# The first FFN layer's bias, relu and fp8 cast and the sum of squares on other engines, with new call orders

### What is the reference?

```python
# x: [16, 96, 96, 96] f32, K = 3, V = 512 prototypes, tokens t = 16 x 9216 x 96
x = x + conv(ln_c(x), w_mask, w_i1, b_i1, w_i2, b_i2, w_l1, b_l1, w_l2, b_l2, w_conv)
#   conv, for each 3x3 patch: y = cosine of its 9 columns (96 channels) with all 512 prototypes;
#   argmax over (prototype, column); a mix of that column and that prototype, with its 9
#   similarities, through three small dense layers (leaky relu, tanh, relu), l2 and w_conv
t = tokens(x)
u = (t - mean(t)) / sqrt(var(t) + 1e-5)
q8(v)  = v rounded to fp8 (5 exponent bits, 2 mantissa bits); q16 the same with 5 and 10 bits
h = relu(q16(q16(q8(u) @ q8(W1).T) + q8(b1)))            # 96 -> 384
t = t + q16(q16(q8(h) @ q8(W2).T) + q8(b2))              # 384 -> 96
```

### Which lines change?

Bias and relu of the hidden layer move from VectorE to ScalarE, which now writes all of `h16` from `y16` in three operations. The cast to fp8 moves from three ScalarE operations to one transfer, issued by GpSimd, that reads the whole `h16` and writes `h8`. ScalarE squares t in one operation into `t_sq`, and VectorE sums it per column in one operation at the start of the next slot. `y16` and `h16` lose their padding. The call orders of the four engines are new. Elsewhere `run.wait(...)`, which leaves out a wait for a value of zero, becomes a plain `wait_ge` with the same semaphore and value.

```diff
-        sq_junk = sb("sq_junk", [P, JC])
+        t_sq = sb("t_sq", [P, JC])
...
-        y16 = sb("y16", [P, NH, 3, TOK + 8], F16)
-        h16 = sb("h16", [P, NH, J, P + 8], F16)
+        y16 = sb("y16", [P, NH, JP], F16)
+        h16 = sb("h16", [P, NH, JP], F16)
...
-        s_h8 = sem("h8_ready")
+        s_h8 = [sem(f"h8_cast{b}") for b in range(2)]
...
+            def hidden8(s):
+                if run.live(s, FFN2):
+                    t = s - FFN2
+                    pool.wait_ge(s_h16, NH * (t + 1))
+                    run.wait(s_f2, 2 * (t - 1))
+                    run.apart()
+                    pool.dma_start(h8[t % 2][:], h16[:]).then_inc(s_h8[t % 2], 16)
...
             def slot(s):
+                gather_x(s)
+                hidden8(s)
                 lock(s)
                 t_norm(s)
+                t_center(s)
                 product(s)
-                t_center(s)
-                gather_x(s)
+                low_x(s)
                 output(s)
-                low_x(s)
                 low_h(s)
                 gather_w(s)
...
-                    act.copy(y16[:, q, r, 0:TOK], bank[0][:, 0:TOK]).then_inc(s_y16, 1)
-
-            def hidden8(s, stage, q):
+                    act.copy(y16[:, q, r * TOK:(r + 1) * TOK], bank[0][:, 0:TOK]).then_inc(s_y16, 1)
+
+            def hidden16(s, stage, q):
 
                 if run.live(s, stage):
                     t = s - stage
-                    run.wait(s_h16, NH * t + q + 1)
-                    run.wait(s_f2, 2 * (t - 1))
-                    run.apart()
-                    act.activation(h8[t % 2][:, q, :].rearrange("p (j l) -> p j l", l=P), h16[:, q, :, 0:P], ACT.Copy,
-                                   saturate=False).then_inc(s_h8, 1)
+                    act.wait_ge(s_y16, NC * t + 3 * (q + 1))
+                    run.landed(s_h8, t - 1)
+                    act.activation(h16[:, q, :], y16[:, q, :], ACT.Relu, bias=f1_b[:, q:q + 1]).then_inc(s_h16, 1)
...
-            def squares(s, js):
+            def squares(s):
 
                 if run.live(s, CONV):
                     t = s - CONV
-                    for j in js:
-                        if j == 0:
-                            run.wait(s_dev, t + 1)
-                            run.wait(s_rt, s - MATCH)
-                            run.apart()
-                        ins = act.activation(sq_junk[:, j * C:(j + 1) * C], t_dev[t % 2][:, j * C:(j + 1) * C],
-                                             ACT.Square, accum_out=va[(s + 1) % 2][:, J + j:J + j + 1])
-                    if js[-1] == J - 1:
-                        ins.then_inc(s_sq, 1)
+                    act.wait_ge(s_dev, t + 1)
+                    run.wait(s_sqd, t)
+                    run.apart()
+                    act.activation(t_sq[:], t_dev[t % 2][:], ACT.Square).then_inc(s_sq, 1)
...
             def slot(s):
+                hidden16(s, FFN2, 2)
                 ffn1_out(s, 0)
                 vcs_out(s)
                 ffn1_out(s, 1)
-                hidden8(s, FFN2, 1)
+                ffn1_out(s, 2)
+                xnt_out(s)
                 high(s)
-                ffn1_out(s, 2)
-                hidden8(s, FFN2, 2)
-                xnt_out(s)
                 ffn1_out(s, 3)
+                mix_out(s)
                 layer1_out(s)
-                mix_out(s)
                 weighted(s)
+                ffn1_out(s, 4)
                 turned(s, 0)
-                ffn1_out(s, 4)
+                ffn1_out(s, 5)
                 turned(s, 1)
                 hidden1_out(s)
-                ffn1_out(s, 5)
-                hidden8(s, FFN, 0)
-                squares(s, range(0, 2))
                 ffn1_out(s, 6)
-                squares(s, range(2, 4))
+                squares(s)
+                ffn1_out(s, 7)
+                hidden16(s, FFN, 0)
                 ffn2_out(s, 0)
-                ffn1_out(s, 7)
+                ffn1_out(s, 8)
                 ffn2_out(s, 1)
-                squares(s, range(4, 7))
-                ffn1_out(s, 8)
-                squares(s, range(7, 9))
+                hidden16(s, FFN, 1)
...
-                    run.wait(s_h8, NH * (t + 1))
+                    run.landed(s_h8, t)
...
             def slot(s):
+                match(s, 0)
+                match(s, 1)
+                ffn1(s, 0)
                 hidden2(s)
-                ffn1(s, 0)
-                match(s, 0)
+                conv(s, 0)
+                match(s, 2)
                 ffn1(s, 1)
-                conv(s, 0)
-                ffn1(s, 2)
-                match(s, 1)
-                conv(s, 1)
-                match(s, 2)
                 turn_x(s)
                 match(s, 3)
+                ffn1(s, 2)
+                conv(s, 1)
                 ffn1(s, 3)
+                turn_mix(s)
                 layer1(s)
-                turn_mix(s)
-                turn(s, 0)
-                ffn1(s, 4)
-                turn(s, 1)
-                hidden1(s)
                 match(s, 4)
                 match(s, 5)
+                ffn1(s, 4)
+                turn(s, 0)
+                turn(s, 1)
                 ffn1(s, 5)
+                match(s, 6)
+                hidden1(s)
+                ffn1(s, 6)
+                pick(s)
+                match(s, 7)
+                ffn1(s, 7)
+                match(s, 8)
                 ffn2(s, 0)
-                pick(s)
-                ffn1(s, 6)
+                ffn1(s, 8)
                 ffn2(s, 1)
-                match(s, 6)
-                ffn1(s, 7)
-                match(s, 7)
-                ffn1(s, 8)
-                match(s, 8)
...
-                        run.wait(s_sq, s - NORM + 1)
+                        dve.wait_ge(s_sqd, s - NORM + 1)
...
-            def ffn_bias(s, stage, q):
-                if run.live(s, stage):
-                    t = s - stage
-                    run.wait(s_y16, NC * t + 3 * (q + 1))
-                    dve.tensor_scalar(h16[:, q, :, 0:P], y16[:, q, :, 0:TOK], f1_b[:, q:q + 1], 0.0, ALU.add,
-                                      ALU.max).then_inc(s_h16, 1)
+            def t_squares(s):
+                if run.live(s, NORM):
+                    dve.wait_ge(s_sq, s - NORM + 1)
+                    ins = dve.tensor_reduce(va[s % 2][:, J:2 * J], t_sq[:].rearrange("p (j c) -> p j c", c=C), AX_X, ALU.add)
+                    ins.then_inc(s_sqd, 1)
...
             def slot(s):
+                t_squares(s)
                 low_part(s)
+                mix_sims(s)
                 x_dif(s)
-                mix_sims(s)
+                x_sum(s)
+                x_sq(s)
                 cos(s)
-                x_sq(s)
-                ffn2_bias(s)
-                x_sum(s)
                 x_norm(s)
                 mix_row(s)
+                variances(s)
                 best_j(s)
-                ffn_bias(s, FFN2, 2)
-                variances(s)
-                normed_x(s)
                 root(s, 0)
                 one_hot(s)
                 root(s, 1)
+                index(s)
+                normed_x(s)
+                root(s, 2)
                 pick_mean(s)
-                root(s, 2)
-                index(s)
                 root(s, 3)
                 root(s, 4)
+                residual(s, 0)
                 root(s, 5)
                 pick_root(s)
+                ffn2_bias(s)
                 root(s, 6)
-                residual(s, 0)
+                y_max(s, 0)
                 residual(s, 1)
                 t_mean(s)
-                y_max(s, 0)
                 remainder(s)
                 y_max(s, 1)
-                ffn_bias(s, FFN, 0)
                 x_stats(s, [0, 1, 2])
                 x_stats(s, [3, 4])
+                y_max(s, 2)
+                x_stats(s, [5])
+                x_stats(s, [6, 7, 8])
                 sims(s)
-                x_stats(s, [5])
-                y_max(s, 2)
                 best_v(s)
-                x_stats(s, [6, 7, 8])
-                ffn_bias(s, FFN, 1)
+                y_max(s, 3)
                 v_index(s)
-                y_max(s, 3)
                 y_max(s, 4)
```

More of the change, by code:

```diff
@@ L206, in build @@
         s_mean = sem("mean_t_ready")
-        s_sq = sem("sq_t_ready")
+        s_sq = sem("t_sq_ready")
+        s_sqd = sem("t_sq_summed")
         s_rest = sem("rest_ready")
@@ L299, in slot @@
                     t = s - STORE
-                    run.wait(s_o, t + 1)
+                    sp.wait_ge(s_o, t + 1)
                     sp.dma_start(out[t], o_pm[t % 2][:]).then_inc(s_os[t % 2], 16)
@@ L339, in gather_x @@
                     t = s - SELECT
-                    run.wait(s_xi, t + 1)
+                    pool.wait_ge(s_xi, t + 1)
                     run.wait(s_xn, t - 1)
@@ L350, in lock @@
                 if run.live(s, MATCH) or run.live(s, NORM):
-                    run.wait(s_rt, s - MATCH + 1)
+                    pool.wait_ge(s_rt, s - MATCH + 1)
+            def hidden8(s):
[5 more added lines that the diff above has]
```

(102 more changed lines are left out.)

### Where does the old version spend its time?

One profiled execution on the slowest core, in us unless ns is written; L12 is line 12 of the kernel. 1 busy time (PEld: TensorE's weight loads), 2 busy tenths in 40 slices (PEclk: granted clock), 3 DMA queues, 4 the chain that ended last, 5 costly groups with the idle time before them and its releaser, 6 DMA issues.

```text
span 2090.8 us, 46997 instructions
## 1 busy us (share of the span) xinstructions
PE 1957.4 (94%) x13105; PEld 1434.5 (69%) x13105; DVE 2003.2 (96%) x6781; ACT 1829.2 (87%) x5381; POOL 1549.9 (74%) x1042
## 2 busy tenths in 40 slices
PE   5899999999999999999999999999999999999975
PEld 4677777777777777767777777777777777777653
DVE  7999999999999999999999999999999999999953
ACT  1179999999999999999999999999999999999997
POOL 2577877878778777787887777878778778787753
PEclk9999999999999999999999999999999999999985
DMA  3322232332322323323233232232332322323111
GB/s 89 97 78 88 94 106 87 98 102 87 108 91 95 105 87 102 97 91 110 86 97 103 87 107 92 95 105 87 102 97 93 108 86 98 103 87 111 46 40 51
DMA packets 65475, 193.27 MB, mean 92 GB/s; under 512 B 13689, under 2 KB 15939, under 8 KB 65219
## 3 DMA queue, kind: packets, MB, share of 16 engines
q1 hardware_dynamic: 52866, 170.80, 25.2%
q0 software_dynamic: 10240, 18.89, 3.0%
q10 hardware_dynamic: 2112, 0.60, 0.1%
HBM read 133.23 MB, written 57.02 MB: 91 GB/s over the span
## 4 chain that ended last, share of the span: by engine, by line
DVE 89%; issue 6%; PE 3%; ACT 1%; POOL 0%; DMA 0%; POOLq 0%; ACTq 0%; DVEq 0%
DVE best_y L1026 28%; DVE h L1043 13%; DVE stats L1035 9%; DVE t_pm L1051 6%; DVE simraw L1077 6%; DVE top_v L1065 4%; DVE w_index L1072 4%; DVE zb L992 3%; DVE xn L984 1%; DVE mix_in L971 1%; DVE m_dif L929 1%; DVE r_u L1010 1%; DVE ra L1018 1%; DVE one_j L903 1%; DVE r_t L1015 1%
## 5 line engine op out<-in xcount | busy, mean ns | idle before, releaser
L1026 DVE TENSOR_REDUCE best_y<-y_ps 128x2 f32<-128x1024 f32 (+1 forms) x640 | 692.7, 1103 | 4.0 <-PE y_ps L651 3.9
L466 ACT CAST y<-bank 128x384 f16<-128x384 f32 x1152 | 550.5, 478 | 140.8 <-PE bank L674 129.8
L649 PE MATMUL y_ps<-proto_hi,xh 96*128 96x512 f32 x1152 | 553.8, 481 | 22.2 <-DVE best_y L1026 10.4
L359 POOL TENSOR_TENSOR tq<-t_dev,ra 128x864 fp8e5<-128x864 f32 x128 | 209.5, 1637 | 401.3 <-DVE ra L1018 401.3
L650 PE MATMUL y_ps<-proto_lo,xh 96*128 96x512 f32 x1152 | 458.4, 398 | 0.0
L651 PE MATMUL y_ps<-proto_hi,xl 96*128 96x512 f32 x1152 | 457.3, 397 | 0.0
L475 ACT ACTIVATE h<-h 128x1152 fp8e5<-128x1152 f16 x384 | 448.3, 1168 | 0.0
L674 PE MATMUL bank<-tqt,f_w 96*128 96x384 f16 x1152 | 390.4, 339 | 26.5 <-ACT y L466 24.6
L403 POOL TENSOR_TENSOR xl<-xc,xh 96x1152 fp32r<-96x1152 f32 x128 | 339.7, 2654 | 26.4 <-ACT xh L536 15.2
L1043 DVE TENSOR_SCALAR h<-y,f_b 128x1152 f16<-128x1152 f16 x384 | 306.1, 797 | 21.0 <-ACT y L466 20.9
L505 ACT ACTIVATE sq_junk<-t_dev 128x96 f32<-128x96 f32 x1152 | 318.8, 289 | 0.9 <-POOL t_dev L371 0.9
(11 more groups left out here) (131 smaller groups left out, 3997.3 us busy)
## 6 DMA issues: line engine op xcount, KB each, us to landing
xc<-x_cm SPq DMA_DIRECT2D x128, 432.0 KB, 4.0
xp<-x_pm SPq DMA_DIRECT2D x128, 432.0 KB, 4.8
out<-o_pm SPq DMA_DIRECT2D x128, 432.0 KB, 2.5
xsel<-x_pm,x_index POOLq DMA_INDIRECT x128, 2.5
wsel<-proto_rows,w_index POOLq DMA_INDIRECT x128, 4.9
proto_rows<-proto SPq DMA_DIRECT2D x1, 384.0 KB, 2.6
proto<-w_mask SPq DMA_DIRECT2D x1, 192.0 KB, 3.4
f_f<-w_1t ACTq DMA_DIRECT2D x1, 144.0 KB
```

The costliest lines, as they stand in the source:

```text
L466: act.copy(y16[:, q, r, 0:TOK], bank[0][:, 0:TOK]).then_inc(s_y16, 1)
L649: pe.matmul(y, hi, proto_hi[:], start=True, stop=False)
L1026: dve.tensor_reduce(best_y[t % 2][:, j0:j1], y_ps[n % 2][:, 0:j1 - j0, :], AX_X, ALU.max).then_inc(s_yd, 1)
```

### How fast was the old version?

| what | before |
|---|---|
| time, median of 3 runs | 2089.93 us (2086.12 to 2092.7) |
| the profiled execution | 2092.94 us |
| its span | 2090.8 us |
| VectorE (DVE) busy | 2003.2 us, 96% |
| TensorE (PE) busy | 1957.4 us, 94% |
| ScalarE (ACT) busy | 1829.2 us, 87% |
| GpSimd (POOL) busy | 1549.9 us, 74% |
| chain that ended last | DVE 89%, issue 6%, PE 3%, ACT 1% |
| granted TensorE clock, mean | 0.981 of full speed |

### Faster or slower?

Change in run time: -4.5%.

The changed kernel took 1996.33 us (median of 4, 1994.72 to 1997.19), the kernel before 2088.26 us beside it. The ratio is 0.9548, with a 95% interval of 0.9528 to 0.9568: 92 us less.

A forecast was written before the change was run, and what follows sets the result against it. VectorE, busy 398.90 of 400 us, was taken to bound the kernel's middle. A slot falling from 15.38 to 14.55 us saves 106 us over 128 tiles, from 2089.9 to 1984 us, range 1938 to 2040.

The forecast's parts named there:

- VectorE's relief: Per slot on VectorE: three bias-and-relu operations off (2.13 us), one sum on (0.95 us), so 1.18 us less if VectorE stays fed.
- VectorE gives up the bound, and TensorE is next: Middle of the kernel: the next bound lies between 14.20 us a slot and TensorE's 14.86 us, which includes modelled ends.
- forecast of 14.55: Expected time of a slot in us after the change, 0.83 us less than the 15.38 us before.
- two bounds, 14.20 and 14.86: Slot times in us: VectorE's after its relief, giving 1939 us in all, and TensorE's busy time before, giving 2023 us.
- The new orders must feed VectorE: Call orders of a slot: scores, products and picks must reach VectorE in time; no size of its own was given.
- 8% chance of slower: GpSimd delivers products and low parts late, VectorE and TensorE wait; half a microsecond more per slot gives 2154 us; chance 0.08.
- ScalarE and GpSimd have room: Per slot: ScalarE gets no fuller, casts of 1167 ns making room; GpSimd's transfer issue, estimated 1 us, fits its 3.0 us wait.
- forecast of 106 us: Whole kernel: 0.83 us less a slot over 128 tiles, from 2089.9 to about 1984 us.

### Why was the prediction right, and where its terms were off?

**VectorE's relief is the main cause: right.** The kernel went from 2088.26 to 1996.33 us, 92 us less. The prediction took three bias-and-relu operations (2.13 us a slot, the time per tile) off the engine that was 99.7% busy and added one sum of 0.95 us. The sum measured 0.96 us. With nothing changed but this sum made a second time, the kernel went from 1996.33 to 2103.44 us, back to the slot of before (15.42 us against 15.44; the longer end told below makes it a little slower still), although ScalarE was still relieved and the new orders were in place. So without VectorE's relief there is no gain; with it, the gain also needs the new orders (below).

**VectorE gives up the bound, and TensorE is next: right, the size in part by luck.** Of the 1.18 us that VectorE gained a slot, 0.84 showed (15.44 to 14.60; the prediction took 15.38 for the first, from a count of 52 tiles in 800 us). The forecast of 14.55 was picked between two bounds, 14.20 and 14.86, and not worked out, so that it came within 0.05 is in part luck. The upper one, TensorE's busy time before, was no floor: the slot went below it. With the sum cut to one of nine columns, which takes 0.8 us a slot of work off VectorE, the kernel took 1991.81 us, almost the same, with TensorE 398.07 us busy in 400: VectorE binds no more. With a pass of the convolution left out as well (0.41 us of TensorE a slot) a slot gave back 0.17 us, and the idle time of TensorE ahead of the FFN's first layer took the other 0.24; the part of it that is a wait for ScalarE to copy out that layer's one PSUM bank rose from 35.1 to 63.3 us in 800. So TensorE's work sets the slot together with this exchange, which lies within 0.2 us of it. How much each holds of the last tenths is not shown.

**"The new orders must feed VectorE": right, and worth more than the text gave it.** The changed operations in the old call orders took 2164.09 us, slower than before, although VectorE had the lighter load; the old operations in the new orders took 2169.90 us. In the former, two bias-and-relu operations hold ScalarE for 2.4 us at the turn of a slot and TensorE waits 0.68 us there in every slot; in the changed kernel TensorE has 2.6 us of other work at that point and does not wait. That is about half of what the old orders cost. In both runs the moved calls had to be placed anew, and other placings may do better; they show that neither half, as placed there, has the gain by itself. The 8% chance of slower was for GpSimd lagging; the nearer danger was this exchange between ScalarE and TensorE.

**ScalarE and GpSimd have room: right, with terms off.** ScalarE's bias and relu cost 1269 ns, against 1167 ns for the cast that it gave up, and its share still fell, because one square took the place of nine squares and nine reads of their sums, which the rows of the prediction did not show: without their overlaps, 0.92 us a slot in place of 2.53. The issue of the transfer took 592 ns, not the estimated 1 us, and GpSimd kept 1.7 us of slack a slot. That the cast had to leave ScalarE is an estimate from these numbers and was not run: ScalarE's 351.67 of 400 us are 12.8 us of the 14.60 us slot, and three casts of 1.17 us more would make 16.3. Nor is it known what the cast by transfer does alone: in the kernel before, with the transfer and without the padding of `y16` and `h16`, the time was 2348.51 us, but VectorE's bias and relu grew there from 797 to 1363 ns apiece, which is 1.7 of the 2.2 us that a slot lost.

**The forecast of 106 us is 14 too much, and most of that is the end of the kernel.** It multiplied the saving of a slot by 128 and left out what a lone tile takes. From GpSimd's first scaling of t to its last, 127 slots on, it took 1841.55 us, before 1945.20 us: 103.6 us less. The first came 2.0 us earlier. But from the last to the end of the span it took 1994.4 - 1955.20 = 39.2 us, before 2090.8 - 2060.87 = 29.9 us, so 9.3 us went back, and 96.4 us are left between the two spans (between the medians, 92). This longer end goes with the changed operations and not with the orders: it is 37.9 us with the changed operations in the old orders and 31.0 us with the old operations in the new ones. Three timelines of the changed kernel's last slot, of ScalarE, GpSimd and TensorE:

```profile
1976.95 2.40 ACT L483 ACTIVATE h<-y,f_b 128x1152 f16<-128x1152 f16 x2
...
1985.22 0.56 ACT L492 CAST z<-bank 128x480 f16<-128x480 f32 x1 [5.88 <-PE bank L685]
```

```profile
1979.95 0.56 POOL L359 DMA_DIRECT2D h<-h  x1 [10.06 <-ACT h L483]
```

```profile
1983.83 2.32 PE L685 MATMUL bank<-f_w,h 128*128 128x96 f16 x27 [7.29 <-issue]
```

The transfer is issued at 1979.95 and the second layer begins at 1983.83, 3.9 us later; TensorE waited 7.29 us there, against 2.76 us in the same place before, which is 4.5 of the 9.3 us. In a slot these microseconds lie under other work, at the end they do not.

### What carries over to other kernels?

Work out each engine's busy time per slot: freeing the fullest engine by x gains only down to where the next one binds, here 0.84 of 1.18 us, and beyond that next to nothing. The busy time of an engine that does not bind yet can overstate its work: TensorE's was 14.9 us a slot before and 14.5 after, with the same matmuls. Moving work to an engine with room moves it into that engine's queue as well, so look at what queues behind the moved operation and which engine waits for that, and give the waiting engine other work for as long. Before an operation's layout is changed on VectorE, look at its duration with GpSimd idle and with GpSimd at work, not at the mean alone.

### What did the runs show of the hardware?

The same bias and relu on VectorE (128x1152, f16) took 0.50 to 0.52 us without padding while GpSimd ran no tensor operation and up to 3.42 us beside one; with padding it took 0.79 to 0.81 us in both cases. The unpadded form is the faster one alone and the dearer one beside GpSimd: its mean was 1363 ns in the kernel before with the cast by transfer, against 797.

A transfer that casts 128x3456 f16 to fp8 cost GpSimd 592 ns to issue and landed after 4.5 us by the page's median. "DMA: Bandwidth & Descriptors" of the Trainium skill, section "SWDGE vs HWDGE vs iDMA", says that only transfers issued by GpSimd can cast; no run here tried another engine.

With the transfer the mean DMA share rose from 0.30 to 0.49, and loads now sometimes come late: VectorE waited eight times for `xp` in 600 to 1400 us, 3.3 us in all, and before not once in the list of waits. That the transfer causes it was not tested. One such wait in VectorE's timeline, in a slot of 14.9 us:

```profile
1005.35 0.90 DVE L1034 BATCH_NORM_STATS2 stats<-xp 128x6 f32<-128x96 f32 x5 [0.65 <-DMA xp<-x_pm]
```
